# Sample 0 in plain float32, transposes in pairs, the output product 7 tiles behind, another order at the start

### What does this kernel compute?

```python
h   = relu(x @ W1[id0] + b1[id0])
z   = x + h @ W2[id0] + b2[id0]
n   = (z - mean(z)) * rsqrt(var(z) + 1e-5)
x1  = x + n * gamma[id0] + beta[id0]
out = x1 + x1 @ W[id1] + b[id1]
```

### Which lines change?

- Sample 0 (tiles 0 to 7) takes `up` and `down` as one float32 product each, straight from `x`, `w1`, `h` and `w2`; its splits of `x`, `h`, `w1` and `w2` go. `w1` and `w2` get a second buffer for that.
- The first nine steps of every engine are written out as an order of their own (`opening`), as is the order of the first loads.
- After that the transposes come two tiles at a time, in two of every four steps, ahead of the other products of the step; `out` is 7 behind `down`, and stands before `up`.
- The remainder of x (`x_lo`) is made by VectorE for tiles 8 to 11 and by GpSimd from tile 12.

The parts of the diff that matter (the loads and ScalarE's list change in the same way):

```diff
-    TURN = -4
-    MERGE = -5
-    OUT = -9
-    FINISH = -10
-    FIRST, LAST = -XHI, TILES - 1 - FINISH
-    DVE_H_SPLITS = 2
+    OUT = -7
+    FINISH = -8
+    LAST = TILES - 1 - FINISH
+
+    OPEN = 9
+    DVE_XLO = 12
     WARM_UPS = 20
...
+    def turned(s):
+
+        first = {1: s - 5, 2: s - 4}.get(s % BLOCK, -1)
+        return (first, first + 1) if there(first) else ()
...
-        w1 = sb("w1", [P, KC, A])
-        w2 = sb("w2", [P, D])
+        w1 = sb("w1", [P, 2, KC, A])
+        w2 = sb("w2", [P, 2, D])
...
@@ vector @@
+            def opening():
+                add_rows(0)
+                statistics(0)
+                mean_variance(0)
+                for i in range(1, KC):
+                    add_rows(i)
+                    rstd_start(i - 1)
+                    rstd_newton(i - 1)
+                    statistics(i)
+                    rstd_end(i - 1)
+                    mean_shift(i - 1)
+                    mean_variance(i)
+                add_rows(4)
+                norm_numbers(3)
+                statistics(4)
+                mean_variance(4)
+                merge(0)
+                merge(1)
+                rstd_start(4)
+                rstd_newton(4)
+                x1_low(0)
+                rstd_end(4)
+                x1_low(1)
+                mean_shift(4)
+                add_rows(5)
+                merge(2)
+                merge(3)
+                statistics(5)
+                x1_low(2)
+                x1_low(3)
+                mean_variance(5)
...
+                add_rows(7)
+                x_lo(8)
+                rstd_start(6)
+                rstd_newton(6)
+                statistics(7)
+                rstd_end(6)
+                mean_shift(6)
+                mean_variance(7)
+                x_lo(9)
+                rstd_start(7)
+                rstd_newton(7)
+                x_lo(10)
+                rstd_end(7)
+                mean_shift(7)
+                x_lo(11)
+                add_rows(8)
+                statistics(8)
+                mean_variance(8)
...
             def step(s):
-                if there(s + MERGE):
-                    merge(s + MERGE)
-                elif there(s + XLO):
-                    x_lo(s + XLO)
+                tiles = turned(s)
+                for i in tiles:
+                    merge(i)
                 if there(s + NORM):
                     rstd_start(s + NORM)
-                if there(s + NORM):
                     rstd_newton(s + NORM)
                 if there(s + DOWN):
                     add_rows(s + DOWN)
                 if there(s + NORM):
                     rstd_end(s + NORM)
-                if there(s + MERGE):
-                    x1_low(s + MERGE)
+                for i in tiles:
+                    x1_low(i)
                 if there(s + NORM):
                     mean_shift(s + NORM)
                 if there(s + DOWN):
                     statistics(s + DOWN)
-                if there(s + MERGE) and there(s + XLO):
-                    x_lo(s + XLO)
-                if there(s + DOWN):
                     mean_variance(s + DOWN)
-                if (s + UP) % BLOCK == BLOCK - 1 and 0 <= (s + UP) // BLOCK < DVE_H_SPLITS:
-                    h_low((s + UP) // BLOCK)
-
-            for s in range(-XLO, LAST + 1):
+
+            opening()
+            for s in range(OPEN, LAST + 1):
                 step(s)
...
@@ gpsimd @@
+            def x_lo(i):
+                pool.wait_ge(xhi_done, i - PER + 1)
+                nc.gpsimd.tensor_tensor(xT_lo[:, i % KC, :], xT[:, i % XC, :],
+                                        xT_hi[:, i % KC, :].bitcast(f32), ALU.subtract).then_inc(xlo_done, 1)
...
+            def opening():
+                for i in range(KC):
+                    bias_rows(i)
+                w_diagonal(0)
+                bias_rows(4)
+                w_low(0, 0)
+                w_low(0, 1)
+                bias_rows(5)
+                w_low(0, 2)
+                w1_low(1)
+                w_low(0, 3)
+                bias_rows(6)
+                bias_rows(7)
+                w2_low(1)
+                bias_rows(8)
+                h_low(2)
+                x_lo(12)
+                bias_rows(9)
+                x_lo(13)
+                bias_rows(10)
+                x_lo(14)
+                bias_rows(11)
+
             def step(s):
-                if (s + UP) % BLOCK == BLOCK - 1 and DVE_H_SPLITS <= (s + UP) // BLOCK < BLOCKS:
-                    h_low((s + UP) // BLOCK)
+                m, part = s // PER, s % PER
+                if there(s + XLO):
+                    x_lo(s + XLO)
                 if there(s + BIAS_ROWS):
                     bias_rows(s + BIAS_ROWS)
-                m, part = s // PER, s % PER
-                if part == 0 and 1 <= m + 1 < SAMPLES:
+                if (s + UP) % BLOCK == BLOCK - 1 and there(s + UP):
+                    h_low((s + UP) // BLOCK)
...
@@ tensor @@
             def up(i):
                 k, blk, m = i % KC, i // BLOCK, i // PER
-                pe.wait_ge(xlo_done, i + 1)
-                if i % PER == 0:
-                    pe.wait_ge(w1lo_done, m + 1)
+                if i < PER:
+                    wait_cols(pe, i)
+                    if i == 0:
+                        pe.wait_ge(w1_in[0], 16)
+                else:
+                    if i < DVE_XLO:
+                        pe.wait_ge(first_xlo_done, i - PER + 1)
+                    else:
+                        pe.wait_ge(xlo_done, i - DVE_XLO + 1)
+                    if i % PER == 0:
+                        pe.wait_ge(w1lo_done, m)
                 if k == 0 and blk >= 2:
                     pe.wait_ge(relu_done, blk - 1)
-                hi, lo = w1_hi[:, m % 2, k], w1_lo[:, m % 2, k]
-                product(h_ps[blk % 2][:], [(hi, xT_hi[:, k]), (lo, xT_hi[:, k]), (hi, xT_lo[:, k])],
-                        first=k == 0, last=k == KC - 1).then_inc(up_done, 1)
-
...
+                if i < PER:
+                    terms = [(w1[:, 0, k], xT[:, i % XC, :])]
+                else:
+                    hi, lo = w1_hi[:, m % 2, k], w1_lo[:, m % 2, k]
+                    terms = [(hi, xT_hi[:, k]), (lo, xT_hi[:, k]), (hi, xT_lo[:, k])]
+                product(h_ps[blk % 2][:], terms, first=k == 0, last=k == KC - 1).then_inc(up_done, 1)
 
             def down(i):
                 blk, m = i // BLOCK, i // PER
                 rows = slice((i % BLOCK) * P, (i % BLOCK + 1) * P)
-                if i % BLOCK == 0:
-                    pe.wait_ge(hlo_done, blk + 1)
-                if i % PER == 0:
-                    pe.wait_ge(w2lo_done, m + 1)
+                if i < PER:
+                    if i % BLOCK == 0:
+                        pe.wait_ge(relu_done, blk + 1)
+                    if i == 0:
+                        pe.wait_ge(w2_in[0], 16)
+                else:
+                    if i % BLOCK == 0:
+                        pe.wait_ge(hlo_done, blk - 1)
+                    if i % PER == 0:
+                        pe.wait_ge(w2lo_done, m)
                 if i >= 2:
                     pe.wait_ge(y_done, i - 1)
-                hi, lo = hT_hi[:, blk % 2, rows], hT_lo[:, blk % 2, rows]
-                product(down_ps[i % 2][:], [(hi, w2_hi[:, m % 2]), (hi, w2_lo[:, m % 2]), (lo, w2_hi[:, m % 2])]
-                        ).then_inc(down_done, 1)
+                if i < PER:
+                    terms = [(hT[:, blk % 2, rows], w2[:, 0, :])]
+                else:
+                    hi, lo = hT_hi[:, blk % 2, rows], hT_lo[:, blk % 2, rows]
+                    terms = [(hi, w2_hi[:, m % 2]), (hi, w2_lo[:, m % 2]), (lo, w2_hi[:, m % 2])]
+                product(down_ps[i % 2][:], terms).then_inc(down_done, 1)
 
             def turn(i):
                 k, blk = i % KC, i // BLOCK
                 if k == 0:
                     pe.wait_ge(norm_done, BLOCK * (blk + 1))
-                if i >= 2:
-                    pe.wait_ge(x1lo_done, i - 1)
+                if i >= 2 and i % 2 == 0:
+
+                    pe.wait_ge(x1lo_done, i)
...
+            def opening():
+                for i in range(KC):
+                    up(i)
+                down(0)
+                down(1)
+                up(4)
+                up(5)
+                down(2)
+                up(6)
+                up(7)
+                down(3)
+                down(4)
+                turn(0)
+                turn(1)
+                down(5)
+                turn(2)
+                turn(3)
+                down(6)
+                down(7)
+                out(0)
+                up(8)
+                up(9)
+                out(1)
+                up(10)
+                up(11)
+                up(12)
+                down(8)
+                up(13)
+
             def step(s):
+                for i in turned(s):
+                    turn(i)
                 if there(s + DOWN):
                     down(s + DOWN)
+                if there(s + OUT):
```

(204 more changed lines are left out.)

24 lines of the change are left out of this document (4 added, 20 removed).

### What did one profiled run look like?

How to read it: one execution, slowest core, us unless ns; L and a number is a source line. 1 busy time by engine, 2 the same in 40 slices (tenths; PEclk the granted TensorE clock), 3 DMA queues, 4 the chain that set the end, 5 groups by cost and what they waited for, 6 DMA issues and landing times.

```text
span 347.7 us, 4910 instructions
## 1 busy us (share of the span) xinstructions
PE 316.9 (91%) x1448; PEld 250.8 (72%) x1448; DVE 284.0 (82%) x707; ACT 221.4 (64%) x402; POOL 178.1 (51%) x140
## 2 busy tenths in 40 slices
PE   8674556999999999999999999999999999999996
PEld 8342334778788787878787878878787878877884
DVE  2597789789998999899998999899999999887410
ACT  3533665487667786677668766778667765766332
POOL 2395545367553846295646755384539580740000
PEclk9985585799999999999999999999999999999999
DMA  5997256256876567746965688646964661111222
GB/s 163 328 375 252 64 167 208 71 161 212 297 247 183 159 216 259 233 139 186 318 204 168 213 286 257 184 151 213 272 226 143 217 233 65 60 60 60 92 90 90
DMA packets 40894, 65.38 MB, mean 188 GB/s; under 512 B 6052, under 2 KB 10148, under 8 KB 40868
## 3 DMA queue, kind: packets, MB, share of 16 engines
q1 hardware_dynamic: 40720, 64.81, 57.8%
q10 hardware_dynamic: 148, 0.26, 0.2%
HBM read 48.29 MB, written 16.78 MB: 187 GB/s over the span
## 4 chain that ended last, share of the span: by engine, by line
DVE 49%; PE 25%; ACT 14%; issue 9%; DMA 2%; SPq 1%; ACTq 0%
PE out_ps L554 17%; DVE xT_lo L389 12%; DVE y L403 10%; DVE x1T_lo L454 9%; DVE turn_ps L447 5%; ACT xT_hi L284 5%; DVE stats L408 4%; PE turn_ps L600 3%; PE h_ps L554 3%; ACT hT L311 3%; DVE shift L438 2%; PE down_ps L554 2%; DVE rstd L432 2%; DMA xT<-x_cols 2%; ACT w_hi L302 2%
## 5 line engine op out<-in xcount | busy, mean ns | idle before, releaser
L329 ACT ACTIVATE y<-y,shift,rstd 128x512 f32<-128x512 f32 x64 | 52.2, 816 | 76.9 <-DVE shift L438 76.9
L554 PE MATMUL out_ps<-x1T_hi,w_hi 128*128 128x512 f32 x256 | 101.1, 395 | 0.0
L554 PE MATMUL out_ps<-x1T_lo,w_hi 128*128 128x512 f32 x256 | 100.4, 392 | 0.0
L554 PE MATMUL out_ps<-x1T_hi,w_lo 128*128 128x512 f32 x256 | 100.2, 391 | 0.0
L500 POOL TENSOR_TENSOR xrow<-xrow,b_rows 128x512 f32<-128x512 f32 x64 | 89.7, 1413 | 1.3 <-DMA b_rows<-b_all 1.3
L389 DVE TENSOR_TENSOR xT_lo<-xT,xT_hi 128x512 fp32r<-128x512 f32 x64 | 71.3, 1115 | 10.9 <-ACT xT_hi L284 10.9
L447 DVE SCALAR_TENSOR_TENSOR turn_ps<-turn_ps,gamma_beta,xT 128x512 f32<-128x512 f32 x64 | 47.6, 744 | 20.1 <-PE turn_ps L600 20.1
L505 POOL TENSOR_TENSOR hT_lo<-hT,hT_hi 128x512 fp32r<-128x512 f32 x14 | 18.1, 1294 | 76.6 <-ACT hT_hi L318 76.6
L554 PEld LDWEIGHTS out_ps<-x1T_lo,w_hi 128*128 128x128 f32 x256 | 48.3, 189 | 10.8
L554 PEld LDWEIGHTS out_ps<-x1T_hi,w_lo 128*128 128x128 f32 x256 | 48.4, 189 | 10.6
L554 PEld LDWEIGHTS out_ps<-x1T_hi,w_hi 128*128 128x128 f32 x256 | 48.4, 189 | 10.3
(11 more groups left out here) (37 smaller groups left out, 375.3 us busy)
## 6 DMA issues: line engine op xcount, KB each, us to landing
xrow<-x_rows SPq DMA_DIRECT2D x32, 512.0 KB, 6.0
out_cols<-out_sb SPq DMA_DIRECT2D x64, 256.0 KB, 4.0
xT<-x_cols SPq DMA_DIRECT2D x30, 512.0 KB, 4.8
w<-w_all SPq DMA_DIRECT2D x8, 1024.0 KB, 6.3
w<-w_all SPq DMA_DIRECT2D x16, 256.0 KB, 5.9
b_rows<-b_all SPq DMA_DIRECT2D x8, 256.0 KB, 5.4
xT<-x_cols SPq DMA_DIRECT2D x3, 256.0 KB, 5.0
xT<-x_cols ACTq DMA_DIRECT2D x1, 256.0 KB, 2.6
```

The lines of the kernel that those rows point to most:

```text
L329: nc.scalar.activation(y[:, i % WR, :], y[:, i % WR, :], ACT.Identity, bias=shift[:, r], scale=rstd[:, r]).then_inc(norm_done, 1)
L554: mm = nc.tensor.matmul(out, lhsT, rhs, start=first and n == 0, stop=last and n == len(terms) - 1)
```

### How long did it take before?

| what | value |
|---|---|
| time, median of 3 runs | 348.62 us (347.25 to 349.91) |
| time of the profiled execution | 349.46 us |
| span of the profiled execution | 347.7 us |
| mean granted TensorE clock | 0.951 |
| busy: PE, PEld | 316.9 us (91%), 250.8 us (72%) |
| busy: DVE, ACT, POOL | 284.0 us (82%), 221.4 us (64%), 178.1 us (51%) |

### Did it help?

Change in run time: -3.0%.

The kernel after takes 338.26 us (median of 4 runs, 337.36 to 338.99) against 349.08 us: the ratio is 0.9695, 95% interval 0.9657 to 0.9734. The traced span falls from 347.7 to 335.6 us.

A forecast was written before the change was run, and what follows sets the result against it. TensorE was taken to bound the full pipeline, about 300 us for 64 tiles, with the other 48 us lost mostly at the start. A net gain of 22 - 7 - 8 = 7 us gave 342 us, range 333 to 350.

The forecast's parts named there:

- TensorE bounds the full pipeline and nothing is won there: Full pipeline: TensorE's work is unchanged, 4.68 us per tile of 18 matmuls and 4 transposes, about 300 us for 64 tiles.
- 4.0 was forecast: Full pipeline: GpSimd, taking x_lo at about 1.3 us, goes from 2.7 to 4.0 us per tile, under 4.68.
- The feared wait of the second pair of transposes for VectorE: Strongest way to slower: second pair waits for both x1_low of the first; 1 us lost in each of 15 blocks makes 357 us.
- the first out comes 22 us earlier, near 40 us: Start: with sample 0 unsplit, the first out begins near 40 us instead of 62.4, 22 us earlier.
- The first addition was put at 17 us: Start: the first addition of rows, at 19.6 us before, should come near 17 us.
- VectorE's order from there to the first `out` was put at 23 us: Start: VectorE's written order up to the fourth tile of x1 takes some 23 us by its durations.
- part of this is given back: Start: of the 22 us gained, 7 us of undone instructions and about 8 us of waits are lost again.
- 34 instructions, 7 us: At the first out, only 8 ups, 8 downs and 4 turns are done, against 15, 11 and 5 before.
- 8 us of waits behind the first outs: Behind the first two outs, TensorE waits for x_lo of tiles 8, 9, 12 and 13, made in line, about 8 us.
- float32 products may cost more: Sample 0: float32 products may cost more than three split ones, but fall where TensorE idles; no size given.

### Why was the prediction right, and where its sum was off?

The main cause of the 10.8 us (338.26 against 349.08) is the start of the pipeline: sample 0 without its splits, together with an order of loads and work on every engine that lets the first tiles through. ScalarE empties the ninth of the 64 `out`s at 88.79 us, before the change at 104.75. TensorE then has 19 instructions more left, 4.1 us at 0.213 us each, so the kernel is ahead by 11.9 us there; behind it a tile costs 4.711 us against 4.693. (The two traced executions end 12.1 us apart, a little more than the medians.)

**That TensorE bounds the full pipeline and nothing is won there** held. VectorE's busy share between 140 and 200 us fell from 93% to 71% and the time of a tile hardly moved. GpSimd went to 50.41/60 x 4.711 = 3.96 us per tile, where 4.0 was forecast; it started from 36.56/60 x 4.693 = 2.86 and not from 2.7, but its bias additions became shorter, 1.30 us for 1.41. The feared wait of the second pair of transposes for VectorE showed once at the start, 1.01 us, and not in the waits between 100 and 260 us.

**That the first out comes 22 us earlier, near 40 us,** was the mis-sized term: it came at 35.2, 27 us earlier. The first addition was put at 17 us and came at 14.0, and VectorE's order from there to the first `out` was put at 23 us and took 21.2. The forecast gave no ground for its 17 us but the splits that go, and left out that the change also brings the rows and their bias in earlier. With sample 0 unsplit alone the addition came at 17.4 us and waited for the bias; with the old loads put back into the new kernel it waited for the bias too, came at 17.0 us, and the time rose from 338.26 to 340.81 us. So 17 us was right for the old loads.

**That part of this is given back** held, nearly to the number, but in part by luck. 34 instructions, 7 us, were forecast as not yet done at that point; counted in the lists it is 31, 6.6 us, as 10 and not 11 `down`s stand ahead of the first `out` before the change. 8 us of waits behind the first outs were forecast: from the first `out` to the ninth, the kernel after took 53.6 us for 200 instructions, 10.9 us over their 42.7, and before the change 42.5 us for 188, 2.4 us over, so 8.5 us more. That gives 27 - 6.6 - 8.5 = 11.9 us, where 22 - 7 - 8 = 7 was forecast. But the waits that the forecast named, for `x_lo` of tiles 8, 9, 12 and 13, are 0.27, 1.10, 4.00 and 0.42 us, only 5.8 in all; the rest was not taken apart (TensorE's granted clock was 0.66 between 50 and 55 us, behind the longest of them). Nor was that longest wait GpSimd making one `x_lo` after another, as forecast: GpSimd sat idle for 3.02 us, since its list, like ScalarE's, has the split of h for tiles 8 to 11 ahead of that of x for tile 12, and h had to wait for its last `up`. Whether the other order would win these microseconds was not tried.

**What the sum did not see** is that the parts need each other. With sample 0 unsplit alone the kernel took 344.82 us, with the new order and sample 0 split 347.39 us, and with both 338.26: gains of 1.3%, 0.5% and 3.1%. In the old loop, with sample 0 unsplit and the new loads, ScalarE waited until 21.5 us for the first layer's weights of sample 1 ahead of the first square root of sample 0, so a first addition at 15.75 us helped nothing (345.52 us); that this one wait is the whole reason was not tested. And two parts that look like gifts to the full pipeline serve the new kernel instead: with single transposes and `out` 9 behind, the new kernel took 342.08 us, with `x_lo` on VectorE throughout 345.72 us. Why a tile takes 4.809 us in that last kernel, when VectorE did the same work before the change at 4.693, is shown in part: between 100 and 260 us TensorE waited 4.3 us for normalised rows, 2.3 in the new kernel and not at all in the old one. That two tiles' merges and remainders now fall into one step of VectorE, ahead of the numbers that these rows need, is argued. Whether `x_lo` on GpSimd or the pairs would do anything in the old kernel was not tried, nor the written start and loads with both of them put back at once.

**That float32 products may cost more** held: the two `up`s from 14.63 us follow each other at (16.35 - 14.63)/2 = 0.86 us, against 3 x 0.227 = 0.68 us for three split ones. That they fall where TensorE idles held for most of the 16, not for all: the first four `up`s and the first `down` are themselves in the chain that ends in the first addition, where the difference makes 5 x 0.18 = 0.9 us by estimate.

```profile
14.63 1.88 PE L696 MATMUL h_ps<-xT,w 128*128 128x512 f32 x4
16.35 1.02 PE L696 MATMUL down_ps<-w,hT 128*128 128x512 f32 x2
```

The Trainium skill, "FP8 and Floating Point Precision", section "TensorE Precision Notes", says that true FP32 takes four passes through the array; by this trace one float32 product takes 0.86/0.227 = 3.8 times the time of a matmul of the reduced format, which agrees.

### What carries over to other kernels?

Where one engine is already full in the steady part, relief of the others there won nothing here over the old order (4.711 us a tile after 4.693), though a new order may need it (4.809 without); look at how much of the full engine's work is left at a fixed mark, not at when the first result appears (with sample 0 split again in the new kernel it came 18 us earlier than before the change, and the time fell by 0.5%). In a start, find each in-order list's first wait for something that later work needs: taking away work pays in full only when nothing else in the lists, and no load, holds the same tile (1.3% alone, 3.1% with the rest). Extra work on the bounding engine costs little where it idles anyway, but it counts where that engine itself stands in the chain.

### What was not expected of the hardware?

`x_lo` on VectorE, two inputs from SBUF, took 0.69 us in places and up to 1.78 us in others of the same trace before the change (mean 1.12). The trace shows what sets them apart: of 62 recorded singly, the 23 during which GpSimd ran nothing took 0.67 to 0.69 us, and the 38 that overlapped a GpSimd operation by 0.27 us or more took 0.82 to 1.75. At 145.30 us, with GpSimd idle from 141.57 to 147.84, one took 0.68 us; at 150.55 us, across two GpSimd operations, one took 1.64. On GpSimd `x_lo` is steady, 1.27 to 1.34 us, and with it gone from VectorE the bias addition of GpSimd fell from 1.41 to 1.30 us in the mean. The Trainium skill, "SBUF — State Buffer", section "Who interferes with whom", says that a VectorE instruction with two SBUF inputs contends with a GpSimd instruction that reads SBUF; these durations agree with that.

The granted clock of TensorE was 0.50 between 30 and 40 us before the change, where the engine was busy 3.29 of 10 us: the lower of its two levels, 1.2 GHz. In the same stretch after, busy 6.74 of 10 us, it was 0.98. Part of the gain may come in this way; how much was not separated.
